# Decoder layer with mixture of experts: choice of experts and ranks moved from the feed-forward to the end of the routing stage

**Profile.** The page is one execution under the profiler, slowest core; times in us unless marked ns, Lnnn a source line. Parts: engine busy times, 40 slices in busy tenths (PEclk is TensorE's granted clock), DMA queues, the critical chain, the costliest instruction groups (busy, mean ns, idle before and its releaser), DMA issues. The chain is left out here.

```text
span 1917.2 us, 39265 instructions
## 1 busy us (share of the span) xinstructions
PE 1686.3 (88%) x10124; PEld 1020.9 (53%) x10125; DVE 1346.0 (70%) x3882; ACT 1033.4 (54%) x2065; POOL 595.3 (31%) x710
## 2 busy tenths in 40 slices
PE   5883899999979959999999999868579799999998
PEld 3552455555446635555556555457435355555554
DVE  3774777777536759898899989734354388888884
ACT  1332576667735549999999999724322122222221
POOL 0013112221235311132213221055157245555541
PEclk8995899999989979999999999979689899999999
DMA  3998555655366753433443443169413223333334
GB/s 126 263 294 202 97 102 105 111 103 99 56 202 227 233 154 71 96 72 86 99 101 66 101 101 79 33 195 314 146 48 94 63 50 55 55 55 55 57 52 121
DMA packets 357215, 222.35 MB, mean 116 GB/s; under 512 B 219205, under 2 KB 333262, under 8 KB 357070
## 3 DMA queue, kind: packets, MB, share of 16 engines
q1 hardware_dynamic: 328470, 151.73, 31.9%
q0 software_dynamic: 28672, 69.75, 15.5%
HBM read 143.35 MB, written 80.81 MB: 117 GB/s over the span
## 5 line engine op out<-in xcount | busy, mean ns | idle before, releaser
L704 DVE CUSTOM_DVE_ANT_0 xa_neg<-xa_sc,kx_bias 128x512 f32<-128x512 f32 x512 | 337.5, 687 | 63.2 <-PE xa_sc L659 53.6
L751 ACT ACTIVATE xa_prob<-xa_neg,xa_nmax 128x512 f32<-128x512 f32 x512 | 352.3, 722 | 26.9 <-DVE xa_nmax L704 24.1
L669 PE MATMUL xa_ptp<-k_ident,xa_prob 128*128 128x128 f32 x2048 | 313.5, 275 | 3.1 <-ACT xa_prob L751 2.0
L1028 DVE CUSTOM_DVE_ANT_0 sa_neg<-sa_sc,kf_causal 128x128 f32<-128x128 f32 (+3 forms) x512 | 232.2, 488 | 86.1 <-PE sa_sc L950 77.2
L669 PEld LDWEIGHTS xa_ptp<-k_ident,xa_prob 128*128 128x128 f32 x2048 | 250.6, 142 | 65.4 <-issue 20.3
L1824 PE MATMUL ff_hp<-xk_w,ff_xgT 128*128 x576 | 260.8, 596 | 0.0
L1063 ACT ACTIVATE sa_pT<-sa_ring 128x512 f32<-128x512 f32 (+3 forms) x512 | 201.2, 444 | 103.7 <-PE sa_ring L989 95.1
L659 PE MATMUL xa_sc<-xa_ks,xa_qs 96*128 96x512 bf16 x512 | 198.1, 388 | 28.3 <-DMA xa_ks<-scratch_parts 28.2
L737 ACT COPY xa_pT<-xa_ptp 128x512 f32<-128x512 f32 x320 | 183.5, 574 | 0.0
L950 PE MATMUL sa_sc<-sa_ks,sa_qs 96*128 96x128 bf16 (+3 forms) x512 | 154.2, 313 | 19.7 <-DMA sa_ks<-scratch_parts 18.0
L1824 PEld LDWEIGHTS ff_hp<-xk_w,ff_xgT 128*128 128x128 f32 x576 | 104.5, 191 | 104.4 <-issue 104.4
(11 more groups left out here) (245 smaller groups left out, 2928.6 us busy)
## 6 DMA issues: line engine op xcount, KB each, us to landing
scratch_qkv<-ps_qkv SPq DMA_DIRECT2D x32, 384.0 KB, 3.1
scratch_parts<-ps_parts POOLq DMA_DIRECT2D x32, 384.0 KB, 3.8
scratch_parts<-pc_parts POOLq DMA_DIRECT2D x32, 384.0 KB, 2.7
ps_src<-scratch_qkv SPq DMA_DIRECT2D x64, 128.0 KB, 4.3
kx_mask<-in_mask_Bx1xSxS_ik_dram SPq DMA_DIRECT2D x8, 1024.0 KB, 8.0
rt_raw<-in_L_ffn_w_dram SPq DMA_DIRECT2D x16, 512.0 KB
sa_qs<-scratch_parts SPq DMA_DIRECT2D x32, 192.0 KB, 2.9
sa_qs<-scratch_parts SPq DMA_DIRECT2D x96, 64.0 KB, 2.7
```

The costliest lines, as they stand in the source:

```text
L669: last = nc.tensor.transpose(ptp[:, i % NPT, kt * P:(kt + 1) * P], prob[:, i % NP_, kt * P:(kt + 1) * P], k["ident"][:])
L704: nc.vector.tensor_tensor_reduce(out=neg[:, j % NA], in0=sc[:, bank_of(j)], in1=bias[:, t], scale=-1.0, scalar=HUGE, op0=ALU.add, op1=ALU. ...
L751: nc.scalar.activation(prob[:, j % NP_], neg[:, j % NA], ACT.Exp, bias=nmax[:, j % NM:j % NM + 1], scale=-1.0).then_inc(prob_done, 1)
L1028: nc.vector.tensor_tensor_reduce(out=neg[:, j % NSC, 0:W], in0=sc[:, j % NSC, 0:W], in1=k["causal"][:, t, 0:W], scale=-1.0, scalar=HUGE, o ...
```

**Timings so far.**

| what | value |
|---|---|
| median of 3 runs | 1912.55 us (1908.97 to 1914.11) |
| the profiled execution, its own time | 1918.79 us |
| the profiled execution, span | 1917.2 us |
| busy share of the span | PE 88%, DVE 70%, ACT 54%, POOL 31% |
| last copy of the routing stage (ScalarE) ends | 1375.57 us |
| first instruction of the feed-forward starts | 1376.44 us |
| the shared expert's transposes and copies in the routing stage | 1370.18 to 1375.57 us |

**Reference program.**

```python
xt = layernorm(x).reshape(-1, D)                  # 4096 tokens, D = 256
scores = softmax(xt @ gate_w.T)                   # E = 8 experts
biased = scores + gate_b
idx = top_k(biased, 2)                            # lower index first among equals
weights = take_along_axis(scores, idx)
cw = sum(one_hot(idx, E) * weights[..., None], axis=1)
h1, h3 = xt @ w1[e].T + b1[e], xt @ w3[e].T + b3[e]      # for every expert e
y = swiglu(h1 * h3) @ w2[e].T + b2[e]
routed = einsum('te,etd->td', cw, y)
shared = swiglu((xt @ sw1.T + sb1) * (xt @ sw3.T + sb3)) @ sw2.T + sb2
out = x + routed + shared
```

**Patch.** The choice of experts and the ranking move from the head of the feed-forward to the tail of the routing stage, on VectorE; their constants are made by GpSimd after the third batch, and their buffers lie in tiles that the routing no longer needs. The gate products of the last batch go ahead of all weight transposes of that batch, and the two counting products ahead of the shared expert's transposes. ScalarE's exponential goes between the third and the fourth weight copy of the last batch. The last batch becomes the first one of the shared expert: its transposed rows stay on the chip, in `k["xT"]`, so they are not loaded and transposed again. The steps of the choice and of the ranking themselves are the same as before, with other buffers.

```diff
-        oT, xnT = (s.sb(n, [P, DK, S]) for n in ("oT", "xnT"))
+        xnT, oT = k["xT"][:, 0], k["xT"][:, 1]
...
+        GATE_STEPS = 17
+        pre, tot = at[:, 0], at[:, 2]
...
+        in_x, in_o, in_oT = flat(x), flat(o), oT.rearrange("p c s -> p (c s)")
+        expg, shift, score, biased, above, pick, s2_, s4_ = (by_token(in_x, n) for n in range(8))
...
+        ca, cb = (in_oT[:, n * 2 * TB * NE:(n + 1) * 2 * TB * NE].rearrange("p (e t) -> p e t", t=2 * TB) for n in range(2))
...
+                def make_constants():
+                    pool.wait_ge(made, 1)
+                    nc.gpsimd.affine_select(out=tri[:], in_=tri[:], compare_op=ALU.is_gt, fill=0.0, base=0,
+                                            pattern=[[1, P]], channel_multiplier=-1).then_inc(tri_done, 1)
+                    nc.gpsimd.memset(ones[:], 1.0).then_inc(tri_done, 1)
+                    nc.gpsimd.iota(iota_i[:], pattern=[[1, ROUTED]], base=0, channel_multiplier=0).then_inc(tri_done, 1)
+                    nc.gpsimd.iota(token_i[:], pattern=[[P, TB]], base=0, channel_multiplier=1).then_inc(tri_done, 1)
+                    nc.gpsimd.memset(k["pay"][:], 0.0).then_inc(pay_0, 1)
...
+                    if b == 2:
+                        make_constants()
...
-                    turn_expert(b, range(NXP))
+                    if b + 1 < B:
+                        turn_expert(b, range(NXP))
...
                     last.then_inc(gate_done, 1)
-                    turn_expert(b, range(NXP, G))
+                    turn_expert(b, range(NXP if b + 1 < B else 0, G))
                     if b + 2 < B:
                         turn_o(b + 2)
+                pe.wait_ge(tri_done, 2)
+                pe.wait_ge(g_step, GATE_STEPS - 1)
+                picked = sel[:].rearrange("p t e -> p (t e)")
+                nc.tensor.matmul(pre, tri[:], picked, start=True, stop=True)
+                nc.tensor.matmul(tot, ones[:], picked, start=True, stop=True).then_inc(counted, 1)
                 turn_expert(NE, range(G))
...
                     keep_weights(b, range(NXP))
                     if b + 1 < B:
                         norm_sqrt(nc, act, k, mv, sd, mv_done, sd_done, b + 1)
+                    else:
+                        act.wait_ge(g_step, 2)
+                        nc.scalar.activation(expg, shift, ACT.Exp).then_inc(exp_done, 1)
                     keep_weights(b, range(NXP, G))
...
+                def choose():
+                    steps = [0]
+                    def then(ins):
+                        steps[0] += 1
+                        ins.then_inc(g_step, 1)
+                        dve.wait_ge(g_step, steps[0])
+                    def wide(a):
+                        return a.rearrange("p (t o) -> p t o", o=1).broadcast_to([P, TB, NE])
+                    logits = gp[:, 0:TB * NE].rearrange("p (t e) -> p t e", e=NE)
+                    then(nc.vector.tensor_reduce(gmax[:], logits, AX_X, ALU.max))
+                    then(nc.vector.tensor_tensor(shift, logits, wide(gmax[:]), ALU.subtract))
+                    dve.wait_ge(exp_done, 1)
+                    then(nc.vector.tensor_reduce(gsum[:], expg, AX_X, ALU.add))
...
+                    then(nc.vector.tensor_tensor(sel[:], above, pick, ALU.add))
+                    then(nc.vector.tensor_tensor(cw[:], sel[:], score, ALU.mult))
+                    assert steps[0] == GATE_STEPS
...
+                def prepare():
+                    for y in (c0, c1, c2_):
+                        then(nc.vector.memset(y[:, :, 0:NE], 0.0))
+                    for y in (ca, cb):
+                        then(nc.vector.memset(y[:, :, 0:TB], 0.0))
+                    for y in (na, nb):
+                        then(nc.vector.memset(y[:], 0.0))
+                    dve.wait_ge(tri_done, 4)
+                    then(nc.vector.tensor_copy(iota[:], iota_i[:]))
+                    then(nc.vector.tensor_scalar(starts[:], iota[:, 0:TB], float(P), None, ALU.mult))
+                    dve.wait_ge(pay_0, 1)
+                    for i in range(2):
+                        then(nc.vector.tensor_copy(k["pay"][:, i, :, 0], token_i[:]))
...
+                def rank():
+                    dve.wait_ge(counted, 1)
+                    then(nc.vector.tensor_copy(ca[:, :, TB:], tot.rearrange("p (t e) -> p e t", e=NE)))
+                    a, b_, d = ca, cb, 1
+                    while d < TB:
+                        then(nc.vector.tensor_tensor(b_[:, :, TB:], a[:, :, TB:], a[:, :, TB - d:2 * TB - d], ALU.add))
+                        a, b_, d = b_, a, 2 * d
...
+                    then(nc.vector.tensor_copy(k["eidx"][:], ef[:]))
+                dve.wait_ge(o_turned, B)
+                prepare()
                 dve.wait_ge(gate_done, B)
-                nc.vector.tensor_copy(k["logits"][:].rearrange("p t e -> p (t e)"), gp[:, 0:TB * NE]).then_inc(lg_done, 1)
-                dve.wait_ge(lg_done, 1)
+                choose()
+                rank()
...
-        xT = s.sb("xT", [P, 2, DK, S])
+        xT = k["xT"]
...
-        def rows(a_, b):
-            return a_[b * S:(b + 1) * S].rearrange("(t p) f -> p t f", p=P)
+        order = (B - 1,) + tuple(range(B - 1))
+        def rows(a_, n):
+            return a_[order[n] * S:(order[n] + 1) * S].rearrange("(t p) f -> p t f", p=P)
...
                 def load(n):
-                    if n > 0:
-                        sp.wait_ge(turned, n)
+                    if n > 1:
+                        sp.wait_ge(turned, n - 1)
...
-                load(0)
                 load(1)
                 for n in range(NR):
                     load_res(n)
...
-                pool.wait_ge(ready, 1)
                 for t in range(TB):
                     for n in range(2):
                         pool.indirect_dma_start(scratch["map"], bass.IndirectOffsetOnAxis(
                             ap=k["slots"][:, n, t:t + 1], axis=0), k["pay"][:, n, t], None).then_inc(mapped, 16)
...
-                def count_picked():
-                    pe.wait_ge(tri_done, 2)
-                    pe.wait_ge(g_step, GATE_STEPS - 1)
-                    picked = sel[:].rearrange("p t e -> p (t e)")
-                    nc.tensor.matmul(pre[:, 0:TB * NE], tri[:], picked, start=True, stop=True)
-                    nc.tensor.matmul(tot[:, 0:TB * NE], ones[:], picked, start=True, stop=True).then_inc(counted, 1)
...
                 def turn(n):
-                    pe.wait_ge(x_in, n * 16 + 16)
+                    pe.wait_ge(x_in, n * 16)
+                    if n > 1:
+                        pe.wait_ge(xT_done, (n - 1) * DK)
+                    turn_batch(nc, pe, k, tp, xin, None, 0, turned)
+                def up(n, i):
+                    u = n * 4 + i
                     if n > 0:
                         pe.wait_ge(xT_done, n * DK)
-                    turn_batch(nc, pe, k, tp, xin, None, 0, turned)
-                def up(n, i):
-                    u = n * 4 + i
-                    pe.wait_ge(xT_done, n * DK + DK)
                     if u >= 2:
...
                         up(n, 1)
-                        if n == 0:
-                            count_picked()
                         if n + 1 < turned_to:
                             turn(n + 1)
...
-                turn(0)
                 batches(0, EARLY, min(EARLY + 1, B))
-                pe.wait_ge(ready, 1)
-                pe.wait_ge(xT_done, min(EARLY + 1, B) * DK)
+                pe.wait_ge(xT_done, EARLY * DK)
...
                 def keep_xT(n):
-                    act.wait_ge(turned, n + 1)
+                    act.wait_ge(turned, n)
...
-                act.wait_ge(g_step, 5)
-                nc.scalar.activation(expg[:], shift[:], ACT.Exp).then_inc(exp_done, 1)
-                keep_xT(0)
                 batches(0, EARLY, min(EARLY + 1, B))
...
-                def choose():
...
-                def rank():
-                    choose()
...
-                rank()
-                dve.sem_inc(ready, 1)
                 batches(0, EARLY)
...
-            k["logits"] = Scope(nc, early, "xp").sb("logits", [P, B * TT, NE])
+            k["xT"] = Scope(nc, early, "xp").sb("xT", [P, 2, DK, S])
```

**After the run.** The kernel now needs 0.56% less time.

The changed kernel takes 1903.15 us (median of 14 runs, 1898.59 to 1908.95); the kernel before took 1913.48 us in the runs beside it (14 runs, 1908.96 to 1920.58). The ratio is 0.9944, with a 95% interval of 0.9932 to 0.9956: 10.7 us less, from 8.4 to 13.0. The profiled execution took 1904.58 us, its span is 1903.0 us.

What follows compares the result with a forecast made beforehand. The prediction took TensorE, standing still for VectorE's ranking, to set the end of the join of routing and feed-forward. A third product 11.6 us earlier and a saved restart of 2.7 us made 14.3 us less: 1898.5 us, range 1892.5 to 1904.5.

Steps and rivals of the forecast that it cites:

- The mechanism: In the first shared batch TensorE waits for VectorE's ranking (12.4 us); with the ranking ahead of the stage's end it no longer waits.
- not free in its new place: At the routing stage's end, exponential, picks, counting, the 12.4 us ranking and stage change put the first shared product near 1385.3.
- forecast: 2 us: At the head of the feed-forward, the first shared product starts near 1385.3, 2 us later than before.
- forecast: 11.6 us: In the first shared batch, the third product comes at 1395.7 instead of 1407.31, 11.6 us earlier.
- The forecast's links: Routing stage's end: picks ready near 1370.0, counting 2 us, ranking 12.4 us, change of stage 0.9 us.
- The second restart: TensorE's restart after waiting for the ranking, ahead of the 32 products, costs about 2.7 us and goes away.
- The rival: Longer idle time before the first shared product: some 32 more products at the lower clock, 0.43 us extra each; about 1912.
- nothing behind should take this back: Behind the join of routing and feed-forward, sending out the map starts earlier too, so the 14.3 us gain should stay.
- all of its 14.3 us: Gain at the join: third product 11.6 us earlier, and the second restart of 2.7 us gone.

**Why the prediction was right, and where it was not.**

**The mechanism held.** The prediction said that TensorE stood still in the first shared batch for VectorE's ranking, and that moving the ranking ahead of the stage's end would remove that wait. It did: the idle time of TensorE ahead of the third part of the first batch's upward products (parts of eight each), 12.7 us ended by VectorE, is gone. Between the first 16 products and the next 32 TensorE lost 14.5 us before and 0.87 us, spent on transposes, after. That is the main cause of the 10.7 us gained (ratio 0.9944, 0.9932 to 0.9956). TensorE still waits for the ranking, but elsewhere and for less: it stands for 9.3 us at the end of the routing stage, from the end of the shared expert's transposes until 1.2 us after the ranking's end. Measured from the landing of the last routed expert's weights, the first 48 shared products end after 53.0 us in both traces of the changed kernel and after 67.0 and 65.9 us in two traces of the kernel before.

**The ranking was not free in its new place, as forecast.** It lengthens the routing stage: the feed-forward's first instruction comes 29.2 us after that landing instead of 19.8 us. The kept rows pay this back, since 6.9 us of row load, transposes and copy fall away, so the first shared product starts only 2.6 us later (forecast: 2 us) and the third part 11.4 us earlier (forecast: 11.6 us). The forecast's links were close one by one: picks 13.4 us after the landing (13.4 measured), 2 us of counting (2.3), 12.4 us of ranking (12.35), 0.9 us for the change of stage (1.2).

**Neither part gives this alone.** With the ranking moved but the first batch loaded again, the 48 products ended after 60.8 and 60.6 us, 5.7 us earlier on the mean, and the time was 0.9994 of before in one set of runs (0.998 to 1.0009) and 0.9971 in another (0.9946 to 0.9996). With the rows kept but the ranking left in the feed-forward they ended after 64.1 us, 2.3 us earlier on the mean, though the first product started 6.8 us earlier than in the first trace of before. TensorE then waited 4.6 us for the choice of experts, counted at a lower clock, and VectorE had its preparing fills and casts in the way. The time was 0.9974 of before (0.9955 to 0.9993). Together it is about 13.4 us (the mean of 67.0 and 65.9, less 53.0), more than the sum: while the ranking sits in the feed-forward, most of what the row load frees is spent waiting for it. The earlier place of the last gate products was moved together with the ranking; what it is worth alone is not shown.

**The second restart was sized right.** The prediction gave 2.7 us for the products that TensorE ran at the lower clock after the wait; the run of 32 products went from 16.32 to 13.74 us, 2.6 us less. The rival, that the longer idle time ahead of the first product would keep the clock low for 32 more products, did not come: the granted clock of that stretch, by windows of the changed kernel (busy time and count of PE, PEld, DVE, ACT and POOL, then the granted clock), is

```profile
1383.30:1386.80 3.50, 3.48 (x4) 1.50 (x5) 0.00 (x0) 0.00 (x0) 2.18 (x3) 0.50 0.63 196
1386.80:1392.40 5.60, 5.60 (x15) 2.53 (x14) 1.27 (x2) 3.18 (x4) 4.38 (x5) 0.95 0.53 167
```

half speed (1.2 GHz) for the first 3.5 us and nearly full (2.4 GHz) from there, 9.10 us for the 16 products, no more than before (9.51 us).

**The step that failed: "nothing behind should take this back".** The prediction took it that, with the map of tokens sent out earlier, all of its 14.3 us would reach the end, which gave 1898.5 us; 10.7 us did, and the time of 1903.15 us lies in the range but 4.7 us above its centre; 0.9 us of that is the time of before, 1913.48 us in the later runs where the sum began at 1912.55. By the traces, two terms account for most of the rest. First, the join itself gained 14.0 us against the trace that the sum was read from and 13.4 us against the mean of two: in that trace the gate products and transposes of the last batch ran at half speed (granted clock 0.50), and a second trace of the same kernel was 1.1 us quicker to the end of the 48 products. Second, behind the join the changed kernel took 496.0 us in both traces, the kernel before 493.6 and 494.2 us: 2.1 us more. They lie in two short stretches where TensorE starts again after a wait. The last 16 products of the two kernels, by windows, before and then after:

```profile
1908.60:1912.40 3.80, 3.72 (x16) 2.96 (x16) 0.72 (x2) 0.00 (x0) 0.00 (x0) 1.00 0.00 0
```

```profile
1893.00:1898.20 5.20, 5.14 (x16) 4.00 (x16) 0.71 (x2) 0.00 (x0) 0.00 (x0) 0.72 0.00 0
```

The same 16 products, behind the same idle time of 2.70 us, ran at a granted clock of 1.00 and of 0.72, which costs 1.4 us; the first eight routed products cost another 1.1 us in the same way. 13.4 - 2.1 = 11.3 us, inside the measured interval; as the timed runs have no traces, this sum is an estimate from two traces of each kernel. A second trace of the kernel before met the dear price at both places too. And the changed kernel with only the exponential put earlier, whose feed-forward is the same, paid it at neither and took 493.3 us behind the join:

```profile
1887.48 3.72 PE L1899 MATMUL ff_yp<-xk_w,ff_a 128*128 128x256 f32 x16 [2.70 <-DVE ff_a L2059]
```

So this is how a restart can fall out, and no wait that the change built; whether the changed order makes it more likely was not settled. Open too is whether the change costs something ahead of the landing: from the start of the routing stage to there the three traces with the ranking in the feed-forward took 105.8 to 108.6 us, the five with it in the routing stage 106.6 to 112.2 us.

**What sets the join now.** With the exponential put ahead of the last batch's weight copies, the 48 products ended 45.8 us after the landing instead of 53.0, and the kernel took 1897.98 us (0.9929 of before, 0.9902 to 0.9957; the interval overlaps that of the changed kernel). So the changed kernel still waits for a chain of VectorE that hangs, by one place in ScalarE's queue, on weights that it does not need. Ahead of that exponential stands a table load of 1.28 us. The Trainium skill ("ScalarE: Activation LUTs", "What ACT_TABLE_LOAD costs") has about 1283 ns for it and a drain of about 1380 ns beside; the trace agrees on the load and shows no such drain, since the exponential starts at 1358.80, 0.01 us after the load ends.

**What to carry to other kernels.**

Two costs in front of the same engine, a load and another engine's serial chain, can be worth more together than the sum of each alone (here 13.4 us against 2.3 and 5.7), when the shorter one hides in the longer; price them along the chain, from one common event, not by their own lengths. When a serial chain is moved ahead of a stage's end, look at what its first link waits for in the queue of its engine: here one place in ScalarE's order was worth another 7.2 us in the traces, of which the few timed runs could not yet show how much reaches the end. For changes under 1%, compare traces from an event next to the change: in eight traces that event came between 1349.8 and 1361.3 us, and in two of one and the same kernel at 1352.1 and 1356.6 us.

**What the runs showed of the hardware that was not expected.**

- A restart of TensorE has no fixed price. The first eight products of the routed part took from 4.95 to 6.39 us in eight traces, at a mean granted clock of 0.72 to 0.56. The last 16 products of the program took 3.72 or 5.1 us, always after an idle time of 2.70 us, at a granted clock of 1.00 or 0.72. The two went together: three traces paid the dear price at both places, five at neither. The Trainium skill ("TensorE: Matmul & The Clock Gate", Part 1) says that the number of products which run at the low clock at the start of a kernel varies between runs of that kernel; the traces show the same at restarts in its middle, as with the 3.72 and 5.09 us of the kernel before.
- A short idle time kept the clock: where TensorE stood for 1.58 us ahead of the first shared batch (rows kept, ranking in the feed-forward), its 16 products ran at a granted clock of 1.00 and took 7.11 us; after 9.31 us of idle time, in the changed kernel, they began at 0.50 and took 9.10 us.
